# First routing's statistics, token rows, row stores and router products moved into the attention stage

**Profile.** The page is one execution under the profiler, slowest core; times in us unless marked ns, Lnnn a source line. Parts: engine busy times, 40 slices in busy tenths (PEclk is TensorE's granted clock), DMA queues, the critical chain, the costliest instruction groups (busy, mean ns, idle before and its releaser), DMA issues. The chain is left out here.

```text
span 864.8 us, 23504 instructions
## 1 busy us (share of the span) xinstructions
PE 712.8 (82%) x9087; PEld 501.0 (58%) x9087; DVE 484.6 (56%) x1105; ACT 417.1 (48%) x595; POOL 402.8 (47%) x642
## 2 busy tenths in 40 slices
PE   5767899989998989994917999993997553999994
PEld 3323545454545454543817999982444453999993
DVE  6863546465555553515584555542998656555552
ACT  6354677777776768781203333323673112333331
POOL 6575151515242425242115666643886304566662
PEclk9897899999999999999557999996998555999997
DMA  5687443534353532002992222213000625122220
GB/s 166 147 196 176 91 134 80 152 72 138 81 147 80 147 65 55 8 3 45 257 200 56 65 65 67 65 42 103 1 0 1 96 43 93 50 64 66 66 61 2
DMA packets 67242, 74.49 MB, mean 86 GB/s; under 512 B 10811, under 2 KB 59581, under 8 KB 65024
## 3 DMA queue, kind: packets, MB, share of 16 engines
q1 hardware_dynamic: 60896, 58.07, 29.0%
q0 software_dynamic: 6240, 14.93, 6.7%
HBM read 40.63 MB, written 32.80 MB: 85 GB/s over the span
## 5 line engine op out<-in xcount | busy, mean ns | idle before, releaser
L520 ACT ACTIVATE prob<-scores 128x768 f32<-128x768 f32 (+1 forms) x192 | 165.2, 882 | 77.6 <-PE scores L647 76.5
L459 POOL TENSOR_SCALAR_AFFINE_SELECT prob<-prob 128x256 f32<-128x256 f32 x256 | 101.1, 410 | 200.2 <-ACT prob L520 198.7
L1204 PE MATMUL ffn_banks<-ffn_xTs,ffn_w1c 128*128 128x128 f32 x1248 | 157.8, 281 | 1.3 <-DVE ffn_xTs L1173 1.3
L1204 PEld LDWEIGHTS ffn_banks<-ffn_xTs,ffn_w1c 128*128 128x128 f32 x1248 | 150.8, 198 | 1.8 <-issue 1.8
L695 PE MATMUL acc<-prob,vpad 128*32 128x64 f32 (+4 forms) x3072 | 130.1, 298 | 10.4 <-issue 10.4
L1144 ACT ACTIVATE ffn_sa<-ffn_banks 128x512 f32<-128x512 f32 x78 | 46.6, 597 | 158.2 <-PE ffn_banks L1204 158.2
L618 DVE TENSOR_REDUCE mx<-scores 128x8 f32<-128x1024 f32 x64 | 78.3, 1224 | 73.6 <-PE scores L676 73.6
L1098 POOL DMA_INDIRECT ffn_xt<-ffn_xn_dram,tokens x78 | 76.3, 978 | 38.1 <-issue 23.2
L1215 PE MATMUL ffn_banks<-w2s,ffn_hgT 128*128 x624 | 90.0, 287 | 3.9 <-DVE ffn_hgT L1184 2.0
L1215 PEld LDWEIGHTS ffn_banks<-w2s,ffn_hgT 128*128 128x128 f32 x624 | 75.8, 192 | 21.4 <-issue 21.4
L524 ACT ACTIVATE prob<-scores 128x1024 f32<-128x1024 f32 x64 | 65.1, 1023 | 29.3 <-PE scores L661 27.6
(11 more groups left out here) (211 smaller groups left out, 1108.8 us busy)
## 6 DMA issues: line engine op xcount, KB each, us to landing
parts_dram<-parts SPq DMA_DIRECT2D x40, 256.0 KB, 2.9
ks<-parts_dram SPq DMA_DIRECT2D x16, 384.0 KB, 4.6
qs<-parts_dram SPq DMA_DIRECT2D x14, 384.0 KB, 4.6
k2s<-parts_dram SPq DMA_DIRECT2D x14, 384.0 KB, 4.6
parts_dram<-parts SPq DMA_DIRECT2D x40, 128.0 KB, 2.9
ffn_xn_dram<-xn SPq DMA_DIRECT2D x8, 516.0 KB, 10.1
ffn_xn_dram<-X SPq DMA_DIRECT2D x8, 512.0 KB, 10.8
w1s<-in_L_ffn_w_dram SPq DMA_DIRECT2D x8, 512.0 KB, 8.1
```

The lines of the kernel that those rows point to most:

```text
L459: sel = nc.gpsimd.affine_select(out=m, in_=m, compare_op=ALU.is_ge, fill=0.0, base=0, pattern=[[0, 2], [1, P]], channel_multiplier=-1)
L520: nc.scalar.activation(prob[:, n % RP, a, :].rearrange("p (h n) -> p h n", h=2)[:, :, 0:w], sc[:, slot:slot + 2, 0:w], ACT.Square, bias=1. ...
L1204: mm = nc.tensor.matmul(up[:, s % 2, a, P * k:P * k + P], w1c[:, s % 2, a, P * k:P * k + P], xT[:, s % R, :], start=True, stop=True)
```

**Starting point.**

| what | value |
|---|---|
| median of 3 runs (lowest to highest) | 866.3 us (865.89 to 868.09) |
| the profiled execution's own time, and its span | 866.77 us, 864.8 us |
| TensorE busy, VectorE busy, ScalarE busy, GpSimd busy over the span | 82%, 56%, 48%, 47% |
| granted TensorE clock: 400 to 410 us, 410 to 460 us, 470 to 480 us (1.00 is full) | 0.91, 0.50, 1.00 |
| TensorE and ScalarE busy in 330 to 390 us (last attention batch), each 10 us | 8.80 to 10.00 us, 7.54 to 8.89 us |
| DMA engines' busy share in 340 to 400 us, each 10 us | 0.01 to 0.07 |
| first routing: first load issued, first expert gather | 404.51 us, 456.02 us |
| SyncE issues nine loads of the recurrence's weights | 433.40 to 439.70 us |

**Reference program.**

```
x = x + attention(layernorm(x))            # 16 heads, linear and window part
x = x + ffn(layernorm(x))                  # the stage that the change touches
x = x + rwkv(layernorm(x))
x = x + ffn(layernorm(x))

def ffn(h):                                # 8 experts, one for each token
    logits = h @ router_w + router_b
    p = softmax(logits); e = argmax(p)
    a, g = split(h @ w1[e]); y = silu(a) * g @ w2[e]
    return y * max(p)
```

**Change tried.** In the last batch and in the tail after it, attention's job list gets four new kinds of job for each batch r: "stat" (layer-norm statistics and scale), "xn" (the normalised rows, into buffers that attention no longer needs), "flip" (transposes) and "logit" (router products and bias). For batches 0 and 1 all four stand between the last batch's units; 2 to 7 have their flips and products in the tail, 4 to 7 behind the last "out". SyncE stores the normalised rows and X batch by batch. The router's weights are loaded at the start. The routing stage loses these steps; its probability is stored with a DMA of its own, of 4096 single numbers, issued behind the recurrence's loads and the expert weights on SyncE. The second routing is as before.

```diff
@@ plan
+            if not after:
+                if n < 6 or n == 8:
+                    bankless("stat", min(n, B - 2))
+                if 1 <= n < 6:
+                    bankless("xn", n - 1)
+                if n in (2, 4):
+                    extra("flip", n // 2 - 1, 0)
+                if n in (4, 6):
+                    extra("logit", n // 2 - 2, 0)
+                if n in (9, 10):
+                    bankless("xn", n - 4)
+                if n == UNITS - 1:
+                    extra("norm", b, 0)
+                    extra("norm", b, 1)
+                    extra("back", b, 0)
-    for kind, count in (("norm", 4), ("back", 2), ("out", 1)):
-        for n in range(count):
-            extra(kind, B - 1, n)
+    tail = itertools.cycle((4, 5, 0, 1, 2, 3))
+    def late(kind, b, n=0):
+        jobs.append((kind, b, n, 0, next(tail)))
+    late("flip", 2)
+    late("norm", B - 1, 2)
+    late("norm", B - 1, 3)
+    late("logit", 2)
+    late("flip", 3)
+    late("back", B - 1, 1)
+    late("logit", 3)
+    late("out", B - 1)
+    bankless("stat", B - 1)
+    bankless("xn", B - 1)
+    for r in range(4, B):
+        late("flip", r)
+        late("logit", r)
@@ build_attention, SyncE
+            for r in range(B):
+                sp.wait_ge(rxn_s, r + 1)
+                rows = rows_dram[T * r:T * r + T].rearrange("(t p) d -> p t d", p=P)
+                sp.dma_start(rows[:, :, 0:P], rows_of(r)).then_inc(row_stored[row_slot(r)], 16)
+                sp.dma_start(rows[:, :, P + 1:], X[:, r * TPB:r * TPB + TPB, :]).then_inc(router.x_rows, 16)
@@ build_attention, ScalarE
+                if kind == "flip":
+                    act.wait_ge(rflip_s, b + 1)
+                    if b >= 2:
+                        act.wait_ge(rlogit_s, b - 1)
+                    nc.scalar.activation(hT[:, u, WIN:], ps, ACT.Copy).then_inc(rxT_s, 1)
@@ build_attention, TensorE
+                if kind == "flip":
+                    take(slot, 1, rxT_s, b + 1)
+                    pe.wait_ge(rxn_s, b + 1)
+                    for t in range(TPB):
+                        tr = nc.tensor.transpose(sc[:, slot, P * t:P * t + P], rows_of(b)[:, t, :], ident[:])
+                    tr.then_inc(rflip_s, 1)
+                if kind == "logit":
+                    take(slot, 1, rout_s, b + 1)
+                    pe.wait_ge(rxT_s, b + 1)
+                    ...
+                    for t in range(TPB):
+                        mm = nc.tensor.matmul(sc[:, slot, E * t:E * t + E], hT[:, u, WIN + P * t:WIN + P * t + P], router.rw[:],
+                                              start=True, stop=True)
+                    mm.then_inc(rlogit_s, 1)
@@ build_route, SyncE (scored is the first routing)
-            for q in range(LN):
-                sp.dma_start(xn_dram[LNT * P * q:LNT * P * (q + 1), P + 1:].rearrange("(t p) d -> p t d", p=P),
-                             X[:, LNT * q:LNT * q + LNT, :]).then_inc(x_out, 16)
-            if weights:
+            if scored:
+                mixing.load(sp)
                 w1, w2, w1s, w2s = weights
                 for e in range(E):
                     sp.dma_start(w1s[:, e, :, :].rearrange("p a n -> p (a n)"), w1[e]).then_inc(w_in, 16)
                     sp.dma_start(w2s[:, e, :, :], w2[e].rearrange("(k p) n -> p k n", p=P)).then_inc(w_in, 16)
-                mixing.load(sp)
-            sp.wait_ge(pmax_s, 1)
-            for q in range(LN):
-                sp.dma_start(xn_dram[LNT * P * q:LNT * P * (q + 1), 0:P + 1].rearrange("(t p) d -> p t d", p=P),
-                             xn[:, LNT * q:LNT * q + LNT, :]).then_inc(xn_out, 16)
+                sp.wait_ge(pmax_s, 1)
+                with nc.allow_non_contiguous_dma("one number to a row"):
+                    sp.dma_start(xn_dram[:, P:P + 1].rearrange("(t p) o -> p t o", p=P), pmax[:].unsqueeze(2)).then_inc(xn_out, 16)
                 sp.wait_ge(w_in, 32 * E)
+                sp.wait_ge(router.x_rows, 16 * B)
+                sp.wait_ge(xn_out, 16)
```

More of the change, by code:

```diff
@@ L3 @@
 from contextlib import ExitStack
+import itertools
 F32 = mybir.dt.float32
@@ L91, in build @@
         half = sb("half", [P, NT])
+        router = Router(nc, ctx, router_w, router_b)
         tokens = sb("tokens", [P, SLOTS, 2], U32)
@@ L95, in build @@
         pmax = sb("pmax", [P, NT])
-        spent = build_attention(nc, x_tiles, norm_w, Wq, Wk, Wv, Wqf, Wkf, Wout, X, ident, identb, mv, rstd, stats, half)
+        spent = build_attention(nc, x_tiles, norm_w, Wq, Wk, Wv, Wqf, Wkf, Wout, X, ident, identb, mv, rstd, stats, half,
+                                router, xn_dram["ffn1"])
         w1s = sb("w1s", [P, E, 2, FFN])
@@ L100, in build @@
         mixing = Mixing(nc, ctx, time_decay, time_first, (mix_k, mix_v, mix_r), (Wk_b, Wv_b, Wr_b, Wo_b))
-        build_route(nc, "ffn1", X, xn, ident, mv, rstd, stats, half, router_w, router_b, tokens, expert,
+        build_route(nc, "ffn1", X, xn, ident, mv, rstd, stats, half, router, tokens, expert,
                     pmax, xn_dram["ffn1"], (w1, w2, w1s, w2s), mixing, spent)
@@ L104, in build, with __init__, sb, load @@
                       (X, x2_dram, xn, ident, mv, rstd, stats, half, mixing))
-        build_route(nc, "ffn2", X, xn, ident, mv, rstd, stats, half, router_w, router_b, tokens, expert,
+        build_route(nc, "ffn2", X, xn, ident, mv, rstd, stats, half, router, tokens, expert,
                     pmax, xn_dram["ffn2"])
         build_experts(nc, "ffn2", ident, w1s, w2s, expert, tokens, xn_dram["ffn2"], out_rows)
+class Router:
+    def __init__(self, nc, ctx, router_w, router_b):
+        def sb(n, shape):
+            return ctx.enter_context(nc.sbuf_tensor(f"router_{n}", shape, F32))
+        self.rw, self.rb, self.logit = sb("rw", [P, E]), sb("rb", [P, E]), sb("logit", [P, NT, E])
+        self.loaded, self.x_rows = (ctx.enter_context(nc.semaphore(n)) for n in ("router_loaded", "residual_rows"))
+        self.router_w, self.router_b = router_w, router_b
+    def load(self, sp):
+        sp.dma_start(self.rw[:], self.router_w).then_inc(self.loaded, 16)
+        sp.dma_start(self.rb[:], self.router_b.partition_broadcast(P)).then_inc(self.loaded, 16)
 class Mixing:
@@ L147, in extra, with bankless @@
         side[0] = 9 - side[0]
+    def bankless(kind, b):
+        jobs.append((kind, b, 0, 0, 0))
     for b in range(B):
@@ L179, in plan, with build_attention @@
                 extra("negmax", 0, 0)
+            if not after:
[13 more added lines that the diff above has]
+                    extra("back", b, 0)
             if n >= 8 and after:
                 jobs.append(("max", b + 1, n - 8, 0, 4))
-    for kind, count in (("norm", 4), ("back", 2), ("out", 1)):
-        for n in range(count):
-            extra(kind, B - 1, n)
-    return jobs
-def build_attention(nc, x_tiles, norm_w, Wq, Wk, Wv, Wqf, Wkf, Wout, X, ident, identb, mv, rstd, stats, half):
+    tail = itertools.cycle((4, 5, 0, 1, 2, 3))
[14 more added lines that the diff above has]
+        late("logit", r)
+    return jobs
+def build_attention(nc, x_tiles, norm_w, Wq, Wk, Wv, Wqf, Wkf, Wout, X, ident, identb, mv, rstd, stats, half,
+                    router, rows_dram):
     LIN = [[(0, 0)], [(1, 0)], [(2, 0), (3, 2 * P)]]
@@ L268, in build_attention, with row_slot, rows_of @@
         pe_go, sp_go = sem("pe_goes"), sem("sp_goes")
+        rstat_s, rscale_s, rxn_s = sem("route_stats"), sem("route_scales"), sem("route_tokens")
+        rflip_s, rxT_s, rlogit_s, rout_s = sem("route_turned"), sem("route_xT"), sem("route_logits"), sem("route_logits_out")
+        row_stored = [sem(f"rows_stored{k}") for k in range(5)]
         block = ctx.enter_context(nc.Block())
+        def row_slot(r):
+            return r % 5
+        def rows_of(r):
+            return hn[:, row_slot(r)] if row_slot(r) < 2 else rem[:, row_slot(r) - 2].rearrange("p (t d) -> p t d", d=P)
         def wide(bank):
@@ L363, in _ @@
                         .then_inc(wo_s, 16)
+            router.load(sp)
             store(0, 0, stored)
@@ L399, in _ @@
                     load_k(b + 2)
+            for r in range(B):
[3 more added lines that the diff above has]
+                sp.dma_start(rows[:, :, P + 1:], X[:, r * TPB:r * TPB + TPB, :]).then_inc(router.x_rows, 16)
+            for r in range(B - 5, B):
+                sp.wait_ge(row_stored[row_slot(r)], 16 * (r // 5 + 1))
         @block.gpsimd
@@ L470, in _ @@
                     ch.link(nc.gpsimd.tensor_scalar(gain[:, part], rstd[:, part], 1.0, None, ALU.add))
+                if kind == "stat":
+                    part = slice(b * TPB, b * TPB + TPB)
+                    pool.wait_ge(rstat_s, b + 1)
+                    ch.link(nc.gpsimd.tensor_scalar(rstd[:, part], mv[:, part, 1], EPS_LN, None, ALU.add))
+                    nc.gpsimd.tensor_tensor(rstd[:, part], rstd[:, part], half[:, part], ALU.pow).then_inc(rscale_s, 1)
                 if (kind, n, a) == ("unit", NL, 0):
@@ L615, in _ @@
```

(120 more changed lines are left out.)

**Outcome.** The edit hardly moved the run time (+0.35%).

The changed kernel takes 868.99 us (median of 20 runs, 863.93 to 873.54) against 865.92 us (20 runs, 860.98 to 869.56): 1.0035 of the kernel before, 95% interval 1.0018 to 1.0051. It is slower by about 3 us.

What follows compares the result with a forecast made beforehand. SyncE's queue was to end the routing: a 27 us stretch goes, but attention ends near 418 us and weights, single numbers, landing and barrier start the experts near 455 us, 1 us earlier; hence 865.0 us, range 857 to 873 us.

Steps and rivals of the forecast that it cites:

- slight lean to faster: Whole kernel: 865.0 us predicted; chance of faster 0.42, of no change 0.27, of slower 0.31.
- attention's end: End of attention, before the routing: forecast near 418 us, 14 us later than before the change.
- what bounds the stage: Routing: a 27 us serial stretch disappears and SyncE's queue becomes the end of the stage.
- the step that failed first: Attention's last batch: two batches' transposes and products between units where TensorE is nearly full cost about 2 us.
- The delay of the last output: Tail: the extra jobs delay the last "out" by some 2.5 us.
- The four batches behind it: Tail, behind the last "out": transposes 0.63 us, copy 0.60 us, products about 0.9 us per batch, so 9 us.
- the single numbers: End of the routing: the DMA of 4096 single numbers, behind the expert weights, takes an estimated 10 us.
- The weights themselves: Routing, on SyncE: nine issues about 5 us, 2 us latency, then 6.3 MB in 18 to 20 us; landed about 443 us.
- a case for a cheap store: End of the routing: if the single numbers are cheap, 5 us, the kernel takes 860 us.
- The way to slower that was named: Single numbers cost 16 us or more and tail at half clock: experts start near 463 us, kernel about 873 us.

**Why the prediction was wrong.**

The prediction was 865.0 us, 1.3 us faster than the kernel before, with a slight lean to faster. The kernel became about 3 us slower, 868.99 us against 865.92 us. That the miss was only 4 us is luck: attention's end was missed by 7 to 10 us, and an error the other way, in the store that ends the routing, gave 6 us back.

The main cause: the router work that moved into attention made attention end later by as much as the routing got shorter, or more. (The last batch is attention's last; the tail is what stands behind its units, up to the routing.) From the last batch's start to the routing's first instruction it took 46.4 us before and 70.3 and 67.0 us in two traces of the changed kernel, 21 to 24 us more; from there to the experts' first gather 51.5 us before and 31.1 and 30.8 us after, 20 to 21 us less. With the transposes and products of six of the eight batches left out, and all else of the change kept, the kernel took 862.10 us, 0.9954 of the kernel before (0.9928 to 0.9981) and 6.2 us under the changed one's 868.32 us on the same chip. So the change pays without that work on TensorE and loses with it. It is not the whole delay: without it the way from the last batch's start to the routing still took 60.1 us, 13.6 us more than before.

**Right: what bounds the stage.** The forecast said that 27 us of serial work would vanish and that SyncE's queue would take over as the end of the stage, since the expert weights cannot start until attention's memory is free. The trace shows it: from the routing's start to the gather's addresses it took 22.8 us, 25 us less than before; the addresses were ready at 447.2 us, the gather started at 455.5 us, and SyncE waited for the store of the 4096 single probabilities. With the recurrence's nine small loads put behind the expert weights the stage fell by 2.8 us, with that store taken out of it by 4.4 us.

**Wrong: the last batch, the step that failed first.** "Two batches' transposes and products sit between units where TensorE is nearly full, about 2 us." The batch became 7.5 to 8 us longer. The work is 3.4 us; 3.4 us more is waiting in program order, 2.0 us for rows that VectorE and GpSimd were still making and 1.4 us for a bank of result memory that VectorE had not yet read. With the jobs placed two to four units later the waits went and the batch fell from 45.4 to 42.4 us, in one trace. With these two batches' jobs left out it took 39.9 and 41.0 us in two traces, still 2.6 to 3.7 us over the 37.3 us of the kernel before: VectorE had 25 us of work in the batch, not 9, and TensorE waited 1.3 us for its sums, a wait that is not there before. The forecast added up TensorE's work, did not ask when the inputs of a job would be ready, and put the other engines' added work at nothing.

**Wrong: the tail.** The delay of the last output was sized well: its products began 8.7 us into the tail against 6.0 us, where 2.5 us more was said. The four batches behind it were put at 9 us, from rows at full clock and an estimate. From the last addition to the routing's first instruction it took 12.1 us, against 0.3 us before: TensorE fell to the half clock, so that a batch's products took 1.87 us, not 1.04. The whole tail took 24.9 us where the forecast comes to 20.6 (9.1 as before, 2.5 and 9 more); in the other trace the clock held longer and it took 22.2 us. With the last four batches' router work left out the kernel took 865.82 us, 1.0003 of the kernel before (0.9977 to 1.0029); but even so 7.7 us stood between the last addition and the routing, for the last batch's statistics, its rows and the landing of their store, which the forecast did not price.

**Wrong, on the other side: the single numbers.** From the landing of the expert weights to the experts' start, 12 us were put for the store of the single probabilities, its landing and a barrier. It was 4.9 us: the store landed 3.7 us behind the last weights, and the gather started 1.2 us later. The weights themselves were sized well, landed 26.2 us after attention's end where 25 us was said. So from attention's end to the experts it took 31 us where 37 us was forecast, which gave back 6 of the 7 to 10 us by which attention's end was missed. The forecast had a case for a cheap store, 5 us, and gave it 860 us; the store was cheap, and the time did not come.

**The way to slower that was named** was the wrong one. It held a dear store of the single probabilities and the half clock in the tail together to be the risk; the half clock came true in part, the dear store did not.

What stays open: the two traces of the changed kernel are of its quicker executions, and their sums over last batch, tail and routing lie 3.5 us above and level with the kernel before. When the last batch starts differs by more than the effect, between 354 and 363 us in ten traces, and the kernel before has one trace only; so a part of the loss that lies before the last batch is not excluded. Of the changed kernel's 32 runs 14 took over 870 us, of the 97 runs of the kernel before 3, and none of the 14 was profiled. The work between the units is the likely source: of the 33 runs of three variants without it none took over 870 us. The half clock in the last batch would fit. The second trace of the changed kernel, of an execution of 866.08 us, has it for a short while, behind a wait of 2.26 us for the first rows: eight transposes took 1.97 us there, not 1.09. That it lasts longer in the slower executions was not shown.

With the two batches' work between the units left out alone the time was 1.0030 of the kernel before (1.0001 to 1.0058), no gain, though its one trace was 5.5 us shorter in that batch than the changed kernel's. A gain showed only where the last four batches' work was left out too (0.9954), or where the nine loads and the store of the probabilities were also taken out of SyncE's way (0.9946, 0.9917 to 0.9974). How the 6 us divide between the two places on TensorE is therefore not settled.

**What to carry to other kernels.**

Moving work off a stage's serial chain into an earlier stage helps only if the earlier stage has room on the engine that bounds it; count the readiness of each job's inputs and banks, not only its busy time, since an engine that works in program order waits with all that stands behind it, as TensorE did here for 2.0 and 1.4 us. If the later stage begins with loads into memory that the earlier stage must give up first, the later stage moves with the earlier one's end: here it kept its 30 to 31 us while attention's length changed by 10 us. Compare stages, cut at the same points of the program, where total times scatter by more than the effect.

**What the runs showed of the hardware.**

The granted clock fell, rose and fell again in the windows of the changed kernel's tail:

```profile
400.00:404.00 4.00, 1.55 (x12) 1.11 (x11) 2.02 (x7) 0.60 (x1) 0.00 (x0) 1.00 0.00 0
404.00:408.00 4.00, 3.72 (x34) 3.43 (x33) 1.94 (x7) 1.72 (x3) 0.00 (x0) 1.00 0.02 4
408.00:412.00 4.00, 4.00 (x23) 3.97 (x22) 0.64 (x2) 0.07 (x1) 0.00 (x0) 0.57 0.00 0
412.00:416.00 4.00, 2.63 (x19) 2.14 (x18) 2.45 (x13) 1.19 (x2) 1.27 (x2) 0.93 0.00 0
416.00:420.00 4.00, 3.31 (x16) 2.91 (x16) 0.45 (x3) 0.60 (x1) 0.00 (x0) 0.50 0.45 131
```

TensorE was busy for 1.55 of 4 us in the first of these, with the full clock; the half clock (1.2 of 2.4 GHz) came while it was busy, from 408 to 412 us for the most part, and the last output's sixteen products, caught in it, took 3.39 us. In the other trace, at the same place of the program, TensorE was busy for the same 1.55 and 3.72 us of two stretches of 4 us, and then the full clock stayed:

```profile
410.80:414.80 4.00, 3.31 (x30) 3.08 (x29) 1.92 (x8) 0.66 (x2) 0.00 (x0) 1.00 0.00 0
```

There the sixteen products took 2.05 us. So the same work just before, to 0.01 us, was followed by the half clock in one execution and by the full clock in the other. The Trainium skill, in "TensorE: Matmul & The Clock Gate", Part 1, says that a clock gate on the array is set by how busy it has been recently, and that the point at which the clock rises varies from run to run. The two traces agree that the point varies; in them it is the fall too that varies.

The store of 4096 single numbers became 4096 packets or nearly (3,557 of under 512 bytes after 448 us), and landed 3 us after the engines were all but idle at 451 us. The Trainium skill, in "DMA: Bandwidth & Descriptors", says under "Rules for kernel authors" that a last dimension that is not contiguous gives one descriptor for each element; the count of packets agrees. Under "Anatomy of one DMA", for DMAs issued from GpSimd, it says that most of a DMA's fixed time of about 2 us is the receipt of its last write. This store was issued from SyncE, and no run here shows what its 3 us between the last packets and the landing consist of.

TensorE stood still for 2.40 us in the last batch of the variant that stored a constant there, had the nine loads behind the weights and left out the work between the units, waiting for nothing that the profile shows. In the changed kernel's trace the largest such gap between that batch's units was 0.76 us, and the last units had 1.8 us. The DMA engines' share between 385 and 390 us was 1.17 in that variant and 0.54 in the changed kernel. The variant that only stored the constant had a share of up to 1.18 in that batch and no gap over 0.62 us between the units. So a high DMA share alone does not make such a gap, and its cause is open.
